# A two-layer graph attention kernel on eight cores: score terms made from weight columns, layer-1 scores spread over the partitions, one bias moved to GpSimd

**Trace summary.** The page is one execution under the profiler, slowest core; times in us unless marked ns, Lnnn a source line. Parts: engine busy times, 40 slices in busy tenths (PEclk is TensorE's granted clock), DMA queues, the critical chain, the costliest instruction groups (busy, mean ns, idle before and its releaser), DMA issues.

```text
span 127.7 us, 2665 instructions; the slowest of 8 cores (126.9 to 127.7 us)
## 1 busy us (share of the span) xinstructions
PE 113.9 (89%) x834; PEld 106.6 (83%) x834; DVE 104.2 (82%) x340; ACT 101.1 (79%) x251; POOL 82.9 (65%) x108
## 2 busy tenths in 40 slices
PE   6969799999999999999999999999999997996300
PEld 6846588899997999999999999999999996986300
DVE  6899399997999686898958988658597998999940
ACT  4437699999999899999999999989849678344160
POOL 5539529398863998299499779925541542936760
PEclk9999999999999999999999999999999999999985
DMA  4999797100200000000000000000000000010313
GB/s 112 148 303 355 219 218 258 42 3 0 85 0 0 5 0 0 5 3 0 0 3 5 0 0 0 0 5 0 0 0 5 3 0 0 0 46 0 125 59 106
DMA packets 3650, 6.75 MB, mean 53 GB/s; under 512 B 418, under 2 KB 1458, under 8 KB 3508
## 3 DMA queue, kind: packets, MB, share of 16 engines
q1 hardware_dynamic: 3604, 6.56, 18.2%
q10 hardware_dynamic: 32, 0.02, 0.0%
HBM read 5.53 MB, written 1.05 MB: 51 GB/s over the span
## 4 chain that ended last, share of the span: by engine, by line
PE 76%; DVE 7%; DMA 5%; ACT 4%; issue 3%; POOL 1%; SPq 1%; DVEq 0%; ACTq 0%
PE bank L429 42%; PE bank L526 18%; PE bank L500 5%; DMA raw_a<-in_w_heads 5%; PE bank L490 3%; PE bank L444 3%; DVE bn L1115 2%; PE bank L550 2%; DVE bank L1109 1%; DVE bank L1100 1%; DVE bn L1088 1%; ACT raw_a L811 1%; POOL wh_lo L300 1%; PE bank L591 1%; ACT raw_b L768 1%
## 5 line engine op out<-in xcount | busy, mean ns | idle before, releaser
L368 POOL TENSOR_TENSOR ht_lo<-elu_w,ht_hi 128x512 fp32r<-128x512 f32 x15 | 19.4, 1296 | 9.0 <-ACT ht_hi L639 9.0
L354 POOL TENSOR_TENSOR att<-att,inv 128x512 f32<-128x512 f32 x16 | 17.1, 1074 | 6.2 <-DVE inv L968 6.2
L429 PE MATMUL bank<-pt_hi,proj_hi 128*128 128x256 f32 x64 | 18.8, 294 | 0.0
L526 PE MATMUL bank<-wo_hi,ht_hi 128*128 128x256 f32 x64 | 18.6, 291 | 0.0
L526 PE MATMUL bank<-wo_hi,ht_lo 128*128 128x256 f32 x64 | 18.1, 282 | 0.0
L526 PE MATMUL bank<-wo_lo,ht_hi 128*128 128x256 f32 x64 | 18.1, 282 | 0.0
L429 PE MATMUL bank<-pt_lo,proj_hi 128*128 128x256 f32 x64 | 18.0, 281 | 0.0
L429 PE MATMUL bank<-pt_hi,proj_lo 128*128 128x256 f32 x64 | 18.0, 281 | 0.0
L707 ACT ACTIVATE att<-att,negmax 128x256 f32<-128x256 f32 x32 | 16.0, 512 | 0.0
L982 DVE SCALAR_TENSOR_TENSOR elu_w<-bank,elu_w 128x512 f32<-128x512 f32 x16 | 11.0, 686 | 3.5 <-ACT elu_w L731 3.3
L960 DVE CUSTOM_DVE_ANT_0 att<-bank,mask 128x256 f32<-128x256 f32 x32 | 12.1, 420 | 1.6 <-PE bank L500 0.8
(11 more groups left out here) (150 smaller groups left out, 396.0 us busy)
## 6 DMA issues: line engine op xcount, KB each, us to landing
x_buf<-in_x_t SPq DMA_DIRECT2D x4, 256.0 KB, 7.6
raw_a<-in_w_heads SPq DMA_DIRECT2D x4, 256.0 KB, 6.6
raw_b<-in_w_out SPq DMA_DIRECT2D x1, 1024.0 KB, 8.5
x_buf<-in_x_rows SPq DMA_DIRECT2D x4, 256.0 KB, 5.7
out_y<-raw_a SPq DMA_DIRECT2D x8, 128.0 KB, 2.0
raw_a<-in_w SPq DMA_DIRECT2D x1, 512.0 KB, 7.7
elu_w<-in_adj SPq DMA_DIRECT2D x1, 256.0 KB, 7.0
a_out_b<-in_a_out SPq DMA_DIRECT2D x1, 256.0 KB, 5.9
```

The lines of the kernel that those rows point to most:

```text
L354: nc.gpsimd.tensor_tensor(att[:, s, :, :], att[:, s, :, :], inv[:, s, :].unsqueeze(2).broadcast_to([P, NC, N]), ALU.mult).then_inc(probs_d ...
L368: nc.gpsimd.tensor_tensor(flat(ht[1][:, s, :, :]), elu_w[:, (i - 1) % ELU_SLOTS, :], flat(ht[0][:, s, :, :]), ALU.subtract).then_inc(h_lo_ ...
L429: mm = nc.tensor.matmul(ps, lhs(a, i), rhs(b, i), start=(start and i == 0 and j == 0), stop=(last_stop and i == n - 1 and j == 2))
L526: mm = nc.tensor.matmul(ps[:, 0:O], ht[s][:, slot, oc, mc * P:(mc + 1) * P], wo[t][:, k, :], start=(k == 0 and j == 0), stop=(k == KC - 1 ...
```

**Timings so far.**

| what | value |
|---|---|
| time, median of 2 runs | 130.02 us (129.22 to 130.82) |
| profiled execution, its own time | 129.54 us |
| its span, slowest core | 127.7 us (all cores 126.9 to 127.7) |
| granted clock, by core | 0.976 to 0.986 |
| PE busy | 113.9 us (89%), 834 matmuls |
| DVE busy | 104.2 us (82%) |
| ACT busy | 101.1 us (79%) |
| POOL busy | 82.9 us (65%) |
| chain that ended last | PE 76%, DVE 7%, DMA 5%, ACT 4%, issue 3% |

**Task.**

```python
def _gat_heads(x, adj, W, a):
    O = W.shape[-1]
    Wh = jnp.einsum('bnf,hfo->bhno', x, W)
    f1 = jnp.einsum('bhno,ho->bhn', Wh, a[:, :O])
    f2 = jnp.einsum('bhno,ho->bhn', Wh, a[:, O:])
    e = f1[:, :, :, None] + f2[:, :, None, :]
    e = jnp.where(e > 0, e, LEAKY_ALPHA * e)
    e = jnp.where(adj[None, None] > 0, e, NEG_INF)
    attn = jax.nn.softmax(e, axis=-1)
    return jnp.einsum('bhnm,bhmo->bhno', attn, Wh)

h = jax.nn.elu(_gat_heads(enc_inputs, adj, W_heads, a_heads))
h = jnp.transpose(h, (0, 2, 1, 3)).reshape(B, N, -1)
out = jax.nn.elu(_gat_heads(h, adj, W_out[None], a_out[None])[:, 0])
y = jnp.maximum(out @ w1 + b1, 0.0) @ w2 + b2 + out
y = (y - mean(y)) / jnp.sqrt(var(y) + LN_EPS) * ln_gamma + ln_beta
result = _layernorm(x + y)
```

**Patch.** Layer 1: `f_rows` uses 4 matmuls instead of 6, with high, high and low terms of each f side by side in the 128 columns of one stationary tile. A constant selector (`f2_sel`) then spreads f2 of each head over all partitions, in one matmul of 256 columns for a head (two heads in a bank), and f1 is brought into columns by two transposes (`f_turned`) and a small sum (`f1_cols`). The leaky step reads the spread f2 from PSUM, adds f1 as its bias and writes to SBUF, in two pieces of 128 x 256 for a head; `logits` reads it there. Layer 2: W_out times a_out is summed once (`u_out`) and stands as two more columns in w_out, so that the projection gives f1 and f2 in columns 256 and 257; `scores2` transposes the broadcast f2 column, and f1 is again the bias of the leaky step. b2 is added by GpSimd to the residual copy of the activation (`out_res`), and its matmul goes. The order lists of all engines and the dictionary of banks are new. Functions that are removed whole are cut to their first line.

```diff
+        lo_sel = sb("lo_sel", [P, H, 2], F32)
+        lo_row = sb("lo_row", [P, 1], F32)
+        f2_sel = sb("f2_sel", [P, H, P], F32R)
         wh = pair("wh", [P, FC, H * O])
-        wo = pair("wo", [P, KC, O])
+        wo = pair("wo", [P, KC, OX])
         w12s = pair("w12", [P, 2, OC, O])
-        u_in = pair("u_in", [P, FC, P])
+        u_in = sb("u_in", [P, FC, P], F32R)
         u_sum = sb("u_sum", [P, FC, H, 2], F32)
         a_out_b = sb("a_out_b", [P, 2 * O], F32)
-        b12r = sb("b12r", [P, 2 * O], F32R)
+        b1r = sb("b1r", [P, O], F32R)
+        b2c = sb("b2c", [P, OC], F32)
+        u2_sum = sb("u2_sum", [P, KC, 2], F32)
+        u2_terms = sb("u2_terms", [P, 2, O], F32)
...
+            nc.gpsimd.memset(f2_sel[:, :, :].bitcast(F32), 1.0).then_inc(pool_chain, 1)
+            pool.wait_ge(pool_chain, 6)
+            nc.gpsimd.affine_select(out=f2_sel[:, :, :], in_=f2_sel[:, :, :], compare_op=ALU.is_ge, fill=0.0,
+                                    base=-TERMS, pattern=[[-HROWS, H], [0, P]],
+                                    channel_multiplier=1).then_inc(pool_chain, 1)
+            pool.wait_ge(pool_chain, 7)
+            nc.gpsimd.affine_select(out=f2_sel[:, :, :], in_=f2_sel[:, :, :], compare_op=ALU.is_ge, fill=0.0,
+                                    base=2 * TERMS - 1, pattern=[[HROWS, H], [0, P]],
+                                    channel_multiplier=-1).then_inc(sel_made, 1)
...
+            def u2_lo():
+
+                pool.wait_ge(u2_hi_done, 1)
+                nc.gpsimd.tensor_tensor(wo[1][:, :, O:OX], u2_sum[:, :, :], wo[0][:, :, O:OX],
+                                        ALU.subtract).then_inc(u2_made, 1)
...
+            def out_res(g):
+                pool.wait_ge(o_elu_done, g + 1)
+                if g == 0:
+                    pool.wait_ge(b2_loaded, 16)
+                if g >= 2:
+                    pool.wait_ge(r_ready, NC * (g - 1))
+                half = [t[:, g % 2, :].rearrange("p (c n) -> p c n", c=OC) for t in (o_res, elu_o)]
+                nc.gpsimd.tensor_tensor(half[0], half[1], b2c[:, :].unsqueeze(2).broadcast_to([P, OC, N]),
+                                        ALU.add).then_inc(o_res_done, 1)
...
-                split_product(ps[:, 0:N], lambda s, i: u_in[s][:, i, :], lambda s, i: xt[s][:, g % 2, i, :],
-                              FC).then_inc(f_ready, 1)
-
-            def scores(g, h):
-
-                ps = take("z", g, h)
-                pe.wait_ge(lr_done, (H + 1) * g + h + 2)
+                for i in range(FC):
+                    for t in range(2):
+                        mm = nc.tensor.matmul(ps[:, 0:N], u_in[:, i, :], xt[t][:, g % 2, i, :],
+                                              start=(i == 0 and t == 0), stop=(i == FC - 1 and t == 1))
+                mm.then_inc(f_ready, 1)
+
+            def f_turned(g):
+
+                ps = bank[BANK["f", g]]
+                pe.wait_ge(f_sp_done, g + 1)
                 for c in range(NC):
-                    mm = nc.tensor.matmul(ps[:, c * N:(c + 1) * N], L[:, c * P:(c + 1) * P], R[:, h, :],
+                    mm = nc.tensor.transpose(ps[:, N + c * P:N + (c + 1) * P], f_sp[:, c * P:(c + 1) * P].bitcast(F32),
+                                             ident[:, :])
+                mm.then_inc(ft_ready, 1)
+
+            def f2_spread(g, half):
+
+                ps = take("z", g, half)
+                pe.wait_ge(f_sp_done, g + 1)
+                if g == 0 and half == 0:
+                    pe.wait_ge(sel_made, 1)
+                for j in range(2):
+                    mm = nc.tensor.matmul(ps[:, j * N:(j + 1) * N], f2_sel[:, 2 * half + j, :], f_sp[:, :],
                                           start=True, stop=True)
                 mm.then_inc(z_ready, 1)
...
+                    pe.wait_ge(u2_made, 1)
                 pe.wait_ge(*h_split(g, h))
                 slot = (item(g, h) - 1) % HT_SLOTS
                 for oc in range(OC):
                     k = OC * h + oc
                     for j, (s, t) in enumerate(((0, 0), (1, 0), (0, 1))):
-                        mm = nc.tensor.matmul(ps[:, 0:O], ht[s][:, slot, oc, mc * P:(mc + 1) * P], wo[t][:, k, :],
+                        mm = nc.tensor.matmul(ps[:, 0:OX], ht[s][:, slot, oc, mc * P:(mc + 1) * P], wo[t][:, k, :],
                                               start=(k == 0 and j == 0), stop=(k == KC - 1 and j == 2))
                 mm.then_inc(po_done[mc], 1)
 
-            def f2_rows(g):
...
             def scores2(g):
                 ps = take("z2", g)
-                pe.wait_ge(lr2_done, g + 1)
+                pe.wait_ge(fc2_done, NC * (g + 1))
                 for c in range(NC):
-                    mm = nc.tensor.matmul(ps[:, c * N:(c + 1) * N], L2[:, g % 2, c * P:(c + 1) * P], R2[:, g % 2, :],
-                                          start=True, stop=True)
+                    mm = nc.tensor.transpose(ps[:, c * P:(c + 1) * P], fc2[:, g % 2, c, 1:2].broadcast_to([P, P]),
+                                             ident[:, :])
                 mm.then_inc(z2_ready, 1)
...
             def r_open(g, c):
 
                 ps = take("r", g, c)
-                pe.wait_ge(o_elu_done, g + 1)
+                pe.wait_ge(o_res_done, g + 1)
                 for oc in range(OC):
                     nc.tensor.matmul(ps[:, oc * P:(oc + 1) * P],
-                                     elu_o[:, g % 2, oc * N + c * P:oc * N + (c + 1) * P], ident[:, :],
+                                     o_res[:, g % 2, oc * N + c * P:oc * N + (c + 1) * P], ident[:, :],
                                      start=(oc == 0), stop=False, is_transpose=True)
-                nc.tensor.matmul(ps[:, 0:O], ones_r[:, 0:P], b12r[:, O:2 * O], start=False, stop=False)
...
             def leaky(g, h):
 
-                act.wait_ge(z_ready, item(g, h))
-                ps = bank[BANK["z", g, h]]
-                nc.scalar.activation(ps[:, :], ps[:, :], ACT.Prelu, alpha=SLOPE).then_inc(leaky_done, 1)
+                i = item(g, h)
+                s = (i - 1) % ATT_SLOTS
+                act.wait_ge(z_ready, NC * g + h // 2 + 1)
+                act.wait_ge(f1_done, g + 1)
+                if i > ATT_SLOTS:
+                    act.wait_ge(t_ready, i - ATT_SLOTS)
+                f2_b = bank[BANK["z", g, h // 2]][:, (h % 2) * N:(h % 2 + 1) * N]
+                for c in range(NC):
+                    ins = nc.scalar.activation(att[:, s, c, :], f2_b, ACT.Prelu, bias=f1c[:, g % 2, c, h:h + 1],
+                                               alpha=SLOPE)
+                ins.then_inc(leaky_done, 1)
...
-            def f2_twins(g, mc):
...
+            def f2_cols(g, mc):
+
+                act.wait_ge(po_done[mc], H * (g + 1))
+                if g >= 2:
+                    act.wait_ge(leaky2_done, g - 1)
+                copy(fc2[:, g % 2, mc, :], bank[BANK["v", g, mc]][:, O:OX]).then_inc(fc2_done, 1)
 
             def v_hi(g, mc):
-                act.wait_ge(f2_sums_done, NC * g + mc + 1)
+                act.wait_ge(po_done[mc], H * (g + 1))
                 ps = bank[BANK["v", g, mc]]
                 copy(v[0][:, g % V_SLOTS, mc, :], ps[:, 0:O]).then_inc(v_hi_done, 1)
 
-            def f2_hi(g):
...
             def leaky2(g):
                 act.wait_ge(z2_ready, g + 1)
-                ps = bank[BANK["z2", g]]
-                nc.scalar.activation(ps[:, :], ps[:, :], ACT.Prelu, alpha=SLOPE).then_inc(leaky2_done, 1)
+                if g == 0:
+                    act.wait_ge(wo_lo_done, 4)
+                    act.wait_ge(u2_made, 1)
+                if g >= 2:
+                    act.wait_ge(t2_ready, g - 1)
+                for c in range(NC):
+                    ins = nc.scalar.activation(att2[:, g % 2, c, :], bank[BANK["z2", g]][:, 0:N], ACT.Prelu,
+                                               bias=fc2[:, g % 2, c, 0:1], alpha=SLOPE)
+                ins.then_inc(leaky2_done, 1)
...
+            def u_lo():
+
+                dve.wait_ge(u_hi_done, 1)
+                hi, lo = (u_in[:, :, :].rearrange("p c (h r) -> p (c h) r", h=H)[:, :, 0:2 * TERMS].rearrange(
+                    "p k (j e) -> p k j e", e=TERMS)[:, :, :, e] for e in (0, 2))
+                nc.vector.tensor_tensor(lo, u_sum[:, :, :, :].rearrange("p c h j -> p (c h) j"), hi,
+                                        ALU.subtract).then_inc(u_made, 1)
+
+            def u_out(k):
+
+                if k == 0:
+                    dve.wait_ge(wo_loaded, 16)
+                    dve.wait_ge(ao_loaded, 16)
+                else:
+                    dve.wait_ge(u2_done, k)
+                for j in range(2):
+                    ins = nc.vector.tensor_tensor_reduce(u2_terms[:, j, :], raw_wo[:, k, :],
+                                                         a_out_b[:, j * O:(j + 1) * O], 1.0, 0.0, ALU.mult, ALU.add,
+                                                         u2_sum[:, k, j:j + 1])
+                ins.then_inc(u2_done, 1)
...
```

(103 more changed lines are left out.)

256 lines of the change are left out of this document (81 added, 175 removed), and 30 rows, old and new, of the table BANK.

**Predicted.** TensorE was taken to set the time from about 10 to 107 us. 130.0 - 2.7 (TensorE) - 1.0 (end) + 0.5 (ScalarE) = 126.8, with earlier first softmaxes 126.6 us, range 123.8 to 130.0.

**Effect.** The edit cost 8.9% of the run time.

The changed kernel took 141.26 us (median of 11 runs, 140.84 to 146.28) against 129.56 us before: the ratio is 1.0886, with a 95% interval of 1.0845 to 1.0926. The forecast was 126.6 us. In some executions the cores of one die show a lower granted clock and take longer; the ratios, and the times of the experiments, are of the others, called undisturbed. The profiled execution's spans were 137.4 to 139.9 us (126.9 to 127.7 us before), and every core's granted clock fell, to 0.932 to 0.958.

The account below looks back on a forecast made before the run.

Parts of the forecast that it names:

- Step 1: TensorE: fewer layer-1 score, score-row and b2 matmuls, less 0.2 us for wider projections; net 3.6 us removed.
- Step 2: TensorE sets the time from about 10 to 107 us, so removals there count in full; 2.7 us gained.
- Step 3: VectorE loses factors and layer-2 sums, gains 16 sums of 0.42 + 0.08 us; some 13 us net, off path until last 20 us.
- Step 4: ScalarE: leaky step in 32 pieces instead of 16 costs 2.7 us more, less 1.5 us for a dropped copy; 0.5 us charged.
- Step 5: After graph 3's last output projection, the road to its softmax loses about 3 us of latency; some 1 us reaches the end.
- The way to lose that was named: ScalarE becomes the limit from 28 to 90 us, its added 3 us appear in full and projections slow: 133 us; slower 0.09.

**Why the prediction was wrong.**

**The main cause.** The change moves VectorE's widest two-operand instructions, 32 logits, 8 logits of layer 2 and 16 sums, from one PSUM and one SBUF operand to two SBUF operands, and such an instruction can be held up while GpSimd works, most of them not at all and the longest by 2.5 us. Before, the 32 logits took 404 to 427 ns each; after, up to 1,498 ns, and the sums up to 2,919 ns. Moving only the layer-1 logits' operand to SBUF in the kernel before, with the wait that this needs, made it 8.7% slower (interval 7.9 to 9.4%), as much as the whole change (8.9%). That wait alone, with the operand left in PSUM, took 133.3 us in one run against 129 to 130 us, so about 4 us of this loss are the wait's and 7 to 8 us the operand's. In the changed kernel, making GpSimd's wide steps one column wide without touching VectorE brought the time from 141.3 to 132.5 us, while the same edit left the kernel before at 129.5 us. The Trainium skill, SBUF — State Buffer, section "SBUF: two separate sides", says that VectorE and GpSimd share one pair of SBUF ports under an exclusive lock: an instruction of VectorE with two SBUF inputs and one of GpSimd that reads SBUF exclude each other, and the one that starts first blocks the other for its whole length. The traces agree with that rule: a sum over a single column took 2.3 us beside GpSimd, and one over 256 columns 0.42 us with GpSimd idle. It also shows a longer wait than for the one instruction that had started first: a sum that began during one GpSimd instruction ended only after the two behind it, 2.92 us later.

**A second cause, near the start.** GpSimd's new order puts two residual additions, whose rows arrived only at 26.55 us, ahead of the first normalisation, which then began at 29.91 us though its factor was ready at 25.8 us. TensorE stood idle for 3.65 us before it. With the new sums cut to one column, moving these additions and GpSimd's small steps for the bias b1 behind the first normalisations brought the time from 136.9 to 135.0 us.

**Step 1, TensorE sheds 3.6 us of matmuls.** Right in count and pace, and worthless. The count fell from 834 to 802, and the wider projections kept their pace: 24 matmuls of 258 columns in 2.87 us in the chain, where 24 of 256 took 2.86 us before.

```profile
56.78 2.87 PE bank L548 x24
```

**Step 2, what TensorE sheds counts in full because TensorE sets the time.** This failed. It holds as long as the others deliver. In the changed kernel TensorE was idle for 8.3 us between 20 and 60 us, and its share of the chain of waits fell from 76% to 28%. Behind its two gaps of over 3 us the granted clock was 0.57 and 0.50; it was 0.79 from 28 to 36 us and 0.86 from 36 to 60 us. That is 8 x 0.21 + 24 x 0.14 = 5.0 us worth of full clock, an upper bound for what the clock cost, since TensorE was idle for some of it.

**Step 3, VectorE loses 13 us and is off the path.** This is the step that failed first. The new sums were priced at 0.42 us, by the row of an instruction that read PSUM; they took 0.92 us in the mean, with a median of 0.41 and a longest of 2.92 us. The logits were taken as unchanged; they went from 12.1 to 17.3 us in layer 1 and from 3.0 to 5.8 us in layer 2. Busy time rose by 6.0 us (104.2 to 110.2), and VectorE made 33% of the chain. A hint stood in the trace of the kernel before: its right factors, a VectorE instruction of another kind with one wide operand, 128 x 256 from SBUF to SBUF, took 0.40 us with GpSimd idle, but two of them took 1.67 us while GpSimd wrote a low part of h, from 37.40 us for 1.31 us. The last view is of that kernel, VectorE and then GpSimd:

```profile
37.51 1.67 DVE L945 TENSOR_SCALAR R<-f_sp,row_h 128x256 fp32r<-128x256 f32 x2
...
40.30 0.40 DVE L945 TENSOR_SCALAR R<-f_sp,row_h 128x256 fp32r<-128x256 f32 x1
```

```profile
37.40 1.31 POOL L368 TENSOR_TENSOR ht_lo<-elu_w,ht_hi 128x512 fp32r<-128x512 f32 x1 [1.06 <-ACT ht_hi L639]
```

**Step 4, ScalarE pays 2.7 us more for the leaky step, of which 0.5 us is felt.** The work was near: 13.3 us against 9.4, so 3.9 us more. The wait was missed. A leaky step that writes to SBUF must first have its slot freed by the transposes of the head four places earlier; in a list worked through in order, everything behind it waits too. That wait alone in the kernel before cost about 4 us (133.3 us in one run, beside 129.0 to 130.6). In the changed kernel, whose lists are new, ScalarE idled for only 0.6 us in front of its leaky steps, so that there its price is not shown.

**Step 5, a shorter road to the last softmax gives 1 us.** The traces bear it out, though no run isolated it. From the end of the last projection by w_out to the transposes behind the last softmax it took 9.3 us before (97.17 to 106.46) and 6.6 us after (110.57 to 117.21), and to the end of the span 30.5 and 29.3 us. The views are of the kernel before, then of the changed one:

```profile
96.89 0.28 PE L526 MATMUL bank<-wo_lo,ht_hi 128*128 128x256 f32 x1
...
106.46 0.63 PE L550 MATMUL bank<-ident,raw_b 128*128 128x128 f32 x4 [0.68 <-ACT raw_b L801]
```

```profile
110.29 0.28 PE L548 MATMUL bank<-wo_lo,ht_hi 128*128 128x258 f32 x1
...
117.21 0.63 PE L565 MATMUL bank<-ident,raw_b 128*128 128x128 f32 x4
```

**The way to lose that was named,** ScalarE as the limit from 28 to 90 us, is not what happened: ScalarE was busy 5.11 of 8 us from 28 to 36 us and 17.83 of 24 us up to 60 us. It was starved like TensorE. From 60 to 90 us it was as full as before (29.34 of 30 us against 29.03), and TensorE lost 0.1 us there.

**What fell on the way.** That the order near the start was the main cause: with the sums and GpSimd's residual additions moved behind the first softmaxes, at full width, the kernel took 141.7 us. Shortening the sums to one column gave 136.9 us, and moving the residual additions as well 135.0 us, with the logits then longer (737 and 707 ns against 585 ns): with the sums short, a single logits instruction took 2.74 us across the end of one GpSimd instruction and all of the next two. The waits for GpSimd moved to the next instruction of their kind.

**What stays open.** How the 11.7 us divide exactly. GpSimd steps of one column also shorten the residual additions near the start and the road from a reciprocal to the transposes, so the 8.8 us that they brought are an upper bound for VectorE's wait. How the 3.0 us that were left (132.5 against 129.5) divide between the remaining wide GpSimd steps, ScalarE's added wait and its longer leaky step was not measured; TensorE's idle time in that run, 4.0 us, lay between 20 and 36 us. Giving the changed kernel's logits a PSUM operand brought them to 419 ns but not the time down (144.8 us, ratio 1.118): the logits of one head then also waited for the leaky step of the other head in the bank, 9.7 us on VectorE. A version with the sums short and the residual additions moved gained nothing by it either; a version without that tie was not tried.

**What to carry to other kernels.**

Price a VectorE instruction by where its operands lie as well as by its shape: a row that reads PSUM says nothing of the same instruction with two SBUF operands where GpSimd is busy, here 83 of 128 us. Before moving an intermediate from PSUM to SBUF, look for the longest instructions of a group beside its median, and for a GpSimd instruction that ends where they end. And count the new buffer's release as a wait on the writer's engine, at the writer's place in its order.

**What the runs showed that was not expected.**

- One VectorE instruction waited behind several GpSimd instructions in a row: the sum that began at 35.34 us lasted 2.92 us, through the end of one GpSimd instruction and all of the next two.
- The wait is no shorter for less work: sums over one column took 148 ns in the median and 2,339 ns at most.
- ScalarE's single instructions looked longer in the changed kernel (the copy to the high part of a probability tile 634 ns in the mean against 594 ns), but they followed each other at the same pace, about 0.5 us; only the busy time and the starts tell the cost.
